# Order of the value products, the scores and the transposes inside one step of an attention pipeline

**Profiler page.** How to read it: one execution, slowest core, us unless ns; L and a number is a source line. 1 busy time by engine, 2 the same in 40 slices (tenths; PEclk the granted TensorE clock), 3 DMA queues, 4 the chain that set the end, 5 groups by cost and what they waited for, 6 DMA issues and landing times.

```text
span 1947.0 us, 105327 instructions
## 1 busy us (share of the span) xinstructions
PE 1879.4 (97%) x44960; PEld 1660.6 (85%) x44960; DVE 1687.1 (87%) x3771; ACT 1354.6 (70%) x3993; POOL 895.9 (46%) x949
## 2 busy tenths in 40 slices
PE   1799999999999999999999999999999999999998
PEld 0688888888888888888888888888888888888887
DVE  5688889898898988889898898989889898898988
ACT  2576777767777676777767777676777767677765
POOL 7654444545445454554545445454544545444000
PEclk9999999999999999999999999999999999999999
DMA  5111111111111111111111111111111111111000
GB/s 161 31 30 30 32 30 33 28 32 30 32 33 28 34 28 32 31 30 34 28 32 31 31 33 28 34 28 33 31 30 33 29 33 30 31 33 25 20 20 18
DMA packets 67862, 64.73 MB, mean 33 GB/s; under 512 B 24056, under 2 KB 54792, under 8 KB 67400
## 3 DMA queue, kind: packets, MB, share of 16 engines
q1 hardware_dynamic: 47432, 37.52, 6.7%
q0 software_dynamic: 19968, 20.49, 5.5%
HBM read 27.24 MB, written 0.01 MB: 14 GB/s over the span
## 4 chain that ended last, share of the span: by engine, by line
PE 93%; POOL 2%; DVE 2%; issue 2%; ACT 1%; DMA 0%; ACTq 0%; POOLq 0%
PE SV L481 21%; PE Ob L498 14%; PE X L467 14%; PE X L460 9%; PE X L462 6%; PE X L461 5%; PE Mb L435 4%; PE Mb L436 4%; PE Mb L437 4%; PE Ob L460 3%; PE Ob L462 3%; PE Ob L461 3%; POOL emb L356 2%; PE Ob L426 2%; PE Mb L453 1%
## 5 line engine op out<-in xcount | busy, mean ns | idle before, releaser
L356 POOL DMA_INDIRECT emb<-L_rec_emb_table,idx_t x624 | 660.8, 1059 | 664.4 <-PE Ob L498 482.7
L751 DVE TENSOR_REDUCE den<-sd 103x16 f32<-103x624 f32 x384 | 308.0, 802 | 189.5 <-ACT sd L624 185.7
L481 PE MATMUL SV<-yv,xs 64*39 64x142 f32 x12288 | 453.8, 285 | 2.6 <-ACT v_sb L627 1.1
L481 PEld LDWEIGHTS SV<-yv,xs 64*39 64x39 f32 x12288 | 344.3, 112 | 55.1 <-issue 28.5
L467 PE MATMUL X<-ident,pn 103*103 103x103 f32 x3072 | 342.8, 254 | 2.4 <-ACT yv L618 2.1
L608 ACT ACTIVATE xs<-Ob 128x312 f32<-128x312 f32 x256 | 110.4, 431 | 333.3 <-PE Ob L498 333.3
L467 PEld LDWEIGHTS X<-ident,pn 103*103 103x103 f32 x3072 | 321.2, 170 | 18.7 <-issue 9.2
L498 PEld LDWEIGHTS Ob<-pt,v_sb 39*32 39x32 f32 x12288 | 264.6, 106 | 84.7 <-issue 83.6
L731 DVE TENSOR_REDUCE mx<-SV 103x8 f32<-103x312 f32 x768 | 332.0, 473 | 4.5 <-PE SV L481 4.5
L736 DVE TENSOR_TENSOR sd<-SV,mx 103x312 f32<-103x312 f32 x768 | 330.6, 472 | 0.1
L333 POOL COPY xs<-embT 64x256 f32<-64x256 f32 x300 | 227.9, 760 | 215.5 <-PE Ob L498 90.9
(11 more groups left out here) (81 smaller groups left out, 2749.0 us busy)
## 6 DMA issues: line engine op xcount, KB each, us to landing
v_x<-v_sb SPq DMA_DIRECT2D x768, 39.0 KB
emb<-L_rec_emb_table,idx_t POOLq DMA_INDIRECT x624, 2.5
xs<-L_rec_W SPq DMA_DIRECT2D x19, 256.0 KB, 3.3
w<-L_rec_W SPq DMA_DIRECT2D x1, 512.0 KB
idx_in<-r_X SPq DMA_DIRECT2D x1, 312.0 KB, 3.9
b_b<-L_rec_b SPq DMA_DIRECT2D x1, 256.0 KB
b_b<-L_rec_b SPq DMA_DIRECT2D x1, 128.0 KB
w_b<-L_rec_W SPq DMA_DIRECT2D x1, 128.0 KB
```

What stands on the lines that cost most here:

```text
L356: nc.gpsimd.indirect_dma_start(out=emb[:, n % ER, f % 2 * D:(f % 2 + 1) * D], out_offset=None, in_=table, in_offset=bass.IndirectOffsetOnA ...
L481: last = nc.tensor.matmul(SV[64 * b:64 * b + F, at:at + YR], x_pair(u, e, p), yv[64 * e:64 * e + D, l, p, :], start=True, stop=True, skip_ ...
L751: nc.vector.tensor_reduce(den[:], pe_sb[:], AX.X, ALU.add).then_inc(den_ready, 1)
```

**Old kernel.**

| what | value |
|---|---|
| median of three runs | 1951.18 us (1946.18 to 1953.76) |
| the profiled execution, its own time | 1948.77 us |
| its span in the trace | 1947.0 us |
| TensorE matmuls, busy | 1879.4 us (97%) |
| TensorE weight loads, busy | 1660.6 us (85%) |
| VectorE, busy | 1687.1 us (87%) |
| ScalarE, busy | 1354.6 us (70%) |
| GpSimd, busy | 895.9 us (46%) |
| chain that ended last: TensorE | 93% |
| chain: scores (L481), value products (L498), transposes (L467) | 21%, 14%, 14% |
| granted TensorE clock | 0.999 of full |

**Reference program.**

```python
def _mhsa(x, Wq, Wk, Wv, Wr):            # x: 2048 x 39 x 64, 2 heads of 32
    q, k, v = (x @ Wq), (x @ Wk), (x @ Wv)      # each reshaped to (B, n, HEADS, dh)
    scores = jnp.einsum('bihd,bjhd->bhij', q, k)
    attn = jax.nn.softmax(scores, axis=-1)
    out = jnp.einsum('bhij,bjhd->bihd', attn, v).reshape(B, n, D)
    return jax.nn.relu(out + x @ Wr)
...
embed_x = emb_table[X + offsets[None, :]]
att = embed_x
for i in range(3):
    att = _mhsa(att, WQ[i], WK[i], WV[i], WR[i])
att_output = relu(att.reshape(B, 39 * 64) @ Wlin)
h = relu(embed_x.reshape(B, 39 * 64) @ W1 + b1)
h = relu(h @ W2 + b2)
dnn_output = relu(h @ W3 + b3)
return sigmoid(att_output + dnn_output)
```

**Modification.** In every step TensorE now issues the transposes in front of the residual product, and the value products in front of the scores. ScalarE copies the transposed weights (pt) right behind the exponential, and the values (v_sb) behind them. The gathers of GpSimd keep their code; they wait for the value products (o_ps), which now stand in front of the scores.

```diff
--- before.py
+++ after.py
@@ -514,8 +514,7 @@
                         at_least(pe, pt_ready, 2 * (u - 1) + h + 1)
                         product(XB[h][:, 0:C], layer_of(s), h * 128, s % XS).then_inc(y_ps, 1)
                     dense(t, ts)
-                transposes_last = u < 1 or layer_of(u - 1) < L - 1
-                if 0 <= u < TOTAL and not transposes_last:
+                if 0 <= u < TOTAL:
                     pe.wait_ge(pn_ready, u + 1)
                     for j in range(2):
                         pe.wait_ge(y_ready, min(2 * s + j + 1, 2 * TOTAL))
@@ -531,16 +530,11 @@
                     product(Ob[:, 0:C], layer_of(u), 256, u % XS)
                 if chunk_at(s):
                     embedding(*chunk_at(s), u < 0)
-                if 0 <= u < TOTAL and transposes_last:
-                    pe.wait_ge(pn_ready, u + 1)
-                    for j in range(2):
-                        pe.wait_ge(y_ready, min(2 * s + j + 1, 2 * TOTAL))
-                        transposes(u, j)
+                if 0 <= u < TOTAL:
+                    attended(u)
                 if s < TOTAL:
                     pe.wait_ge(y_ready, 2 * s + 2)
                     scores(s)
-                if 0 <= u < TOTAL:
-                    attended(u)
 
             pe.wait_ge(lin_sum, TILES * UL)
             for t in range(TILES):
@@ -622,12 +616,6 @@
                     at_least(act, pn_ready, u)
                     act.wait_ge(sd_ready, 2 * u + 2)
                     nc.scalar.activation(pe_sb[:], sd[:], ACTF.Exp).then_inc(e_ready, 1)
-                    at_least(act, o_ps, u - VS + 1)
-                    for j in range(2):
-                        nc.scalar.copy(v_sb[:, u % VS, :, regions(j), :], sv_values[:, :, regions(j), :]).then_inc(v_ready, 1)
-                if s < TOTAL and ts == H1T_AT:
-                    act.wait_ge(h1T_ps, t + 1)
-                    nc.scalar.activation(h1T[:].rearrange("q k b -> q (k b)"), Mb[:], ACTF.Relu).then_inc(h1T_ready, 1)
                 u = s - PV_AT
                 if 0 <= u < TOTAL:
                     at_least(act, o_ps, u)
@@ -635,6 +623,14 @@
                         act.wait_ge(t_ps, 2 * u + j + 1)
                         nc.scalar.copy(pt[:, j * (G // 2):(j + 1) * (G // 2), :, :].rearrange("q g b f -> q (g b) f"),
                                        XB[j][0:KR, :].rearrange("q (n f) -> q n f", f=64)[:, :, 0:F]).then_inc(pt_ready, 1)
+                u = s - EXP_AT
+                if 0 <= u < TOTAL:
+                    at_least(act, o_ps, u - VS + 1)
+                    for j in range(2):
+                        nc.scalar.copy(v_sb[:, u % VS, :, regions(j), :], sv_values[:, :, regions(j), :]).then_inc(v_ready, 1)
+                if s < TOTAL and ts == H1T_AT:
+                    act.wait_ge(h1T_ps, t + 1)
+                    nc.scalar.activation(h1T[:].rearrange("q k b -> q (k b)"), Mb[:], ACTF.Relu).then_inc(h1T_ready, 1)
                 if converted_at(s):
                     convert_high(*converted_at(s))
             act.wait_ge(fin_pe, 2)
```

**After the run.** Change in run time: +0.60%.

| what | before | changed |
|---|---|---|
| median of ten runs | 1951.53 us (1946.18 to 1953.76) | 1961.42 us (1958.72 to 1967.07) |
| ratio to before, 95% interval | | 1.0060 (1.0046 to 1.0074) |
| the profiled execution, its span | 1947.0 us | 1960.6 us |

A forecast was written before the change was run, and what follows sets the result against it. The prediction took TensorE to bound the kernel, at 93% of the chain that ended last. It summed 1951 + 8 + 1 to 4 to about 1960 us, range 1932 to 1980.

The forecast's parts named there:

- TensorE bounds the kernel, and the change only reorders: Whole step of some 4.85 us: TensorE's work makes up 93% of the chain, and the diff removes no instruction.
- The residual product behind the transposes costs 0.03 us in 256 steps, 8 us: Residual product moved behind the float32 transposes: its first matmul takes 0.17 us against 0.14, 8 us more over 256 steps.
- Without an embedding transpose, 0.07 us because the residual product comes directly before small products: Four steps a tile where value products directly follow the residual: 1.18 against 1.11 us, at most 64 x 0.07 = 4 us.
- No new wait; gathers stay off the chain: Copies and gathers beside TensorE's products: the copies come in time, no wait is added and gathers do not lengthen the chain.
- The slack of the copies: ScalarE's copies: pt ready about 1003.50, value products start 1003.6; values copied until about 1004.15, scores want them from 1004.3.
- The slack of VectorE's first maximum: VectorE's maximum starts up to 0.7 us later, inside its idle time before the denominator in most steps.
- The gap before the small products is paid twice a step either way: TensorE's idle time before small products' weight loads, about 0.2 us a step: assumed paid twice a step in either order.
- The rival in which value products behind full-array work save 0.1 us a step: Value products no longer wait for scores to drain: 38 us over 384 steps, 1922 us; faster by over 0.5% given 0.29.

**Why the time was forecast rightly, and where the reasons were wrong.**

The forecast was 1960 us, and the kernel took 1961.42 us, 0.60% above before (0.46 to 0.74). That the two lie so close is luck: terms that were not in the forecast offset each other.

Two things slow the kernel down. In this section a position is a step's place in its tile (0 to 23), a median step is the median length of one position over 14 tiles, and a shuffle is GpSimd's rearranging of the next tile's embeddings behind five of the positions.

The main cause that the runs show is the gathers, which now run beside the scores. Taking it away gave back more than any other single step, and it does not hang on where the instructions lie. With the gathers alone put back behind the scores, and all else as changed, the kernel took 1955.38 us, 0.27% above before (0.16 to 0.38), so they are about 0.33 points of the 0.60, or some 6 us (with the two intervals taken together, give or take 0.18 points; 0.20 of 0.51 points by the medians alone). The median steps say the same: 116.57 us a tile against 116.14, times 16 tiles 7 us. The path: in the steps behind a GpSimd shuffle the gather starts 0.25 us ahead of the step, VectorE's second maximum starts 0.42 us late, the exponential and the copy of the transposed weights follow, and TensorE's value products start 0.15 us later where no embedding transpose lies between (4.91 against 4.77 us a step) and 0.05 us later where one does (4.93 and 4.92 against 4.87).

The second cause is scattered stalls of TensorE: above the median steps, a tile lost 1.22 us against 0.45 us before, 11 us over 14 tiles of the one trace of each kernel, more than the gathers in that trace. They stayed at 1.26 us with the gathers put back and at 0.49 us with only the transposes moved, and rose to 1.03 us with the value products in front of the scores in a third of the steps: they come mostly with the value products' new place. With 128 more TensorE instructions ahead of the loop other steps stalled, the loss of the changed kernel fell to 0.38% (1957.89 us) and the kernel before stayed as it was (1950.77 us). Of 60 stops of TensorE over 0.3 us in seven traces, 57 ended 1.1 to 1.7 us after a transfer of its instructions had ended. A small part of the scattered loss is another wait: 21 times in the changed kernel's trace the value products waited for the transfer of the values (v_x), 2.6 us beyond the usual 0.2 us gap. Against both stand the order itself, about 2 us less over 16 tiles, and a first tile that took 3.0 us less.

Point by point:

- *TensorE bounds the kernel, and the change only reorders.* Right: it is 92% of the chain afterwards. Value products, scores and the next step's first product cost 0.72, 1.11 and 0.34 us in either order. With the gathers put back, a tile's median steps sum to 116.14 us against 116.27 before, so the order itself costs nothing net. What was left out is that the order also moves when the other engines start, and when instructions arrive.
- *The residual product behind the transposes costs 0.03 us in 256 steps, 8 us.* Right in size for a step with an embedding transpose (4.85 to 4.88 us), and with the gathers put back the 16 positions whose transposes moved cost 0.43 us a tile, 7 us in all. But 0.03 us is a net: from its start to that of the next group, the residual product took 0.52 us instead of 0.43, the embedding transpose 0.20 instead of 0.11, and the transposes 0.67 instead of 0.82. And it is only part of the account: the eight steps a tile that had the transposes first already became 0.43 us shorter in sum, 7 us in all; their value products went from up to 0.82 us to 0.72 us. The forecast had no such term. Why they were longer before stays open.
- *Without an embedding transpose, 0.07 us because the residual product comes directly before small products.* The reading failed: the 1.18 us against 1.11 us of the scores was a step of the kernel before at position 19. At the same position one tile later the first score product started at 1329.54, right behind ScalarE's first value copy, which began at 1329.04 and takes some 0.39 us; this fits a wait for that copy. Residual product to scores took 0.76 us there and 0.60 us at position 20, where the residual product also stands directly before the scores. The real growth at positions 13 and 16 was 0.16 us a step, and 0.15 of it went with the gathers.
- *No new wait; gathers stay off the chain.* Wrong, and this is the step that holds the main cause. The slack of the copies was computed from one timeline in which the exponential starts 1.5 us into the step. Nothing was allowed for a gather that now overlaps VectorE's maximum. GpSimd itself stayed at 2% of the chain; it reached TensorE through VectorE and ScalarE. A smaller new wait is that for the transfer of the values (2.6 us in all). The slack of VectorE's first maximum was judged rightly: it started at most 0.6 us later in the step.
- *The gap before the small products is paid twice a step either way.* Right in effect, with idle of about 0.2 us before the value products in 192 of some 205 steps and before the query-key products in 205; before, it showed 206 times before the value products and 73 times before the scores, and was part of the transposes' 0.82 us elsewhere. The rival in which value products behind full-array work save 0.1 us a step did not happen: in most steps their piece stayed 0.72 us. Its time, 1922 us, lay below the stated range, which began at 1932.
- *What was not seen:* transposes first depends on value products first. With the transposes alone moved the kernel took 1975.08 us, 1.29% above before, since ScalarE's activation still waited for value products at the step's end, so its copies of the query-key products came late and held up the transposes by about 0.10 us in 13 steps a tile. With value products first and the transposes left last in the first two layers it took 2054.19 us, 5.4% more, since the transposed weights were not yet copied. With the value products first, ScalarE's activation starts 1.1 to 1.3 us earlier in the step; that head start pays for the transposes' place.
- *The stalls* were not foreseen either. In both kernels they show as waits for nothing that the profile names, up to 1.4 us long in the changed one, often in the middle of the scores or the query-key products. They are tied to the arrival of instructions: the transfers of queue q8 normally follow one another by 5.0 us, and 57 of 60 stops ended 1.1 to 1.7 us after one had ended. The transfers themselves took about 1.1 us, as usual; 53 of the 57 had started 6 us or more after the one before, as about one in nine does. Between 175 and 1830 us intervals above 7.5 us came 4 times before and 17 times afterwards (5 and 15 with 128 more instructions ahead of the loop). With the transposes alone moved there were 10, and the steps over 0.35 us above their median made 7.5 us against 4.7 before and 13.5 in the changed kernel. Why the new order makes transfers start later stays open. The Trainium skill, page "Runtime: NRT & Kernel Launch", section "Instruction fetch mechanics", says that an engine's instructions are refilled in blocks of 16 KiB, 256 instructions, and that the cost of crossing one is mostly hidden. The trace agrees with the block size (359 transfers, 5.88 MB); here the crossings were not all hidden.

**What to carry to other kernels.**

When one product moves in a pipelined step, recompute when each engine that waits for it starts, also those off the chain: here GpSimd's earlier start hurt through VectorE and ScalarE, and ScalarE's earlier start paid for the transposes. Hold the side engine's start with one extra wait and time it; that alone recovered about half of the loss. Before pricing a neighbour from one row, compare the same pair at other positions of the loop (0.76 us and 0.60 us here), and judge a change by median steps and scattered stalls apart, as a few microseconds of the latter depend on where the instructions lie.

**What the runs showed of the hardware.**

- A gather that starts 0.10 us after VectorE's first maximum goes with a second maximum 0.42 us late, at four positions in nearly every tile; one that starts 0.5 us sooner goes with at most 0.15 us in the median, though it also overlaps, and one that started 0.01 to 0.02 us sooner at a fifth position went with none in 9 of 13 tiles. The maxima themselves took 0.48 us in each case; only the start of the second moved. The Trainium skill, page "SBUF — State Buffer", section "Who interferes with whom", says that a VectorE reduction on this chip never contends with GpSimd. The unchanged 0.48 us agrees; the late start is there all the same. With the gathers held back the delay was gone, so it belongs to the gather's timing; what passes it on was not found.
- 128 more instructions ahead of the loop, 64 idle transposes in a waiting time, moved every stall of TensorE over 0.35 us to another step and took the changed kernel from 0.60 to 0.38% above before; the kernel before took the same time with them (ratio 1.0002, 0.9991 to 1.0013).
- TensorE's instructions came in transfers of 16 KiB, one every 5.0 us in this loop of 234 products and weight loads a step. Of 60 stops of TensorE over 0.3 us, 57 ended 1.1 to 1.7 us after the end of such a transfer, and 53 of these transfers had started 6 us or more after the one before. The steps that stalled lay 15 to 16 steps apart or a multiple of it, as the border between two transfers does, and moved by eight steps with 128 more instructions.
